# Moving one split weight tile from the second interaction layer to the first, and running the perceptron once per block

### What does this kernel compute?

```python
def _L0_rec_ref(hash_x, W0, W1):
    x0 = hash_x                                   # (B, 39, 16)
    B, F0, D = x0.shape
    z0 = jnp.einsum('bid,bjd->bdij', x0, x0).reshape(B, D, F0 * F0)
    cur0 = jax.nn.relu(jnp.einsum('bdk,kl->bld', z0, W0))       # 128 channels
    next_h, direct0 = jnp.split(cur0, 2, axis=1)
    z1 = jnp.einsum('bid,bjd->bdij', x0, next_h).reshape(B, D, F0 * next_h.shape[1])
    cur1 = jax.nn.relu(jnp.einsum('bdk,kl->bld', z1, W1))
    return jnp.sum(jnp.concatenate([direct0, cur1], axis=1), axis=-1)

z = _L0_rec_ref(e, L0_rec_W0, L0_rec_W1)
h = jnp.concatenate([z, dense_ctx], axis=1)
h = jnp.maximum(h @ W_top1 + b_top1, 0.0)
h = jnp.maximum(h @ W_top2 + b_top2, 0.0)
y = h @ W_top3
```

### Which lines change?

The split counts become `SPLIT0, SPLIT1 = [2, 1], [2, 2, 2, 2]`: in each half and bank the third L1 group has two split tiles instead of three, and the second L0 group one instead of none. Every slab now has a split, so the separate semaphore for `high` falls away and ScalarE waits on `used`, which is signalled after a slab's last product. The perceptron takes the 128 columns of one block, in every block from the second, with its three layers behind slabs 4, 6 and 9.

```diff
-SPLIT0, SPLIT1 = [2, 0], [2, 2, 3, 2]
-MOST = 3
+SPLIT0, SPLIT1 = [2, 1], [2, 2, 2, 2]
+MOST = 2
...
-            def round_high(slabs, i, n, k):
+            def round_high(slabs, i, n):
...
                 act.wait_ge(made, n + i + 1)
-                if not (isinstance(at, int) and at < HIGHS):
-                    act.wait_ge(high_used, at + 1 - HIGHS)
+                if not (isinstance(n, int) and n + i < HIGHS):
+                    act.wait_ge(used, n + i + 1 - HIGHS)
...
-                    if i == 14 and turn is not None:
+                    if i == 11 and turn is not None:
                         score(turn, cols, at)
-                    if i == 20 and turn is not None:
+                    if i == 15 and turn is not None:
                         act.wait_ge(y_stored, 16 * (turn + 1))
...
             body(0)
-            body(1)
+            body(1, turn=0, cols=slice(0, PART), at=0)
             with act.Fori(1, PAIRS - 1) as g:
-                body(2 * g, turn=g - 1, at=(g - 1) * PAIR)
-                body(2 * g + 1)
+                body(2 * g, turn=2 * g - 1, cols=slice(PART, PAIR), at=g * PAIR - PART)
+                body(2 * g + 1, turn=2 * g, cols=slice(0, PART), at=g * PAIR)
...
-                        if c == 0:
-                            last.then_inc(high_used, 1)
                 last.then_inc(used, 1)
...
                     if turn is not None:
-                        if i == 3:
-                            mlp1(turn, cols, blocks)
+                        if i == 4:
+                            mlp1(turn, cols, contexts)
                         if i == 6:
                             mlp2(turn, cols)
-                        if i == 12:
+                        if i == 9:
                             mlp3(turn, cols)
-                        if i == 18:
+                        if i == 14:
                             pe.wait_ge(y_ready, turn + 1)
...
             body(0, more_x=1)
-            body(1, more_x=2, odd=True)
+            body(1, 0, 1, more_x=2, odd=True)
             with pe.Fori(1, PAIRS - 1) as g:
-                body(2 * g, g - 1, blocks=2 * g, more_x=g + 1)
-                body(2 * g + 1, more_x=g + 2, odd=True)
+                body(2 * g, 2 * g - 1, g, more_x=g + 1)
+                body(2 * g + 1, 2 * g, g + 1, more_x=g + 2, odd=True)
```

More of the change, by code:

```diff
@@ L83 @@
 K_BLOCK, K_AHEAD = splits(BLOCK), splits(PROLOGUE) + splits(FIRST) - splits(BLOCK)
-assert all(len(slabs) % SLOTS == splits(slabs) % HIGHS == 0 for slabs in (PROLOGUE, FIRST, BLOCK))
+assert all(len(slabs) % SLOTS == len(slabs) % HIGHS == 0 and splits(slabs) == len(slabs) for slabs in (PROLOGUE, FIRST, BLOCK))
 TCH = 5
@@ L190, in cin_kernel @@
         low_made = sem("low_made")
-        high_used = sem("high_used")
         next_h_ready = sem("next_h_ready")
@@ L339, in body @@
                 if context is not None:
-                    pair, at = context
-                    if not fixed(pair, 0):
-                        sp.wait_ge(m1_done, pair)
+                    turns, at = context
+                    if not fixed(turns, 0):
+                        sp.wait_ge(m1_done, turns)
                     sp.dma_start(feat_b[HALF:, :], ctx_t[:, bass.ds(at, PAIR)]).then_inc(context_in, 16)
@@ L360, in _ @@
             with sp.Fori(1, PAIRS - 1) as g:
-                body(2 * g, context=(g, sp.snap(g * PAIR)))
+                body(2 * g, context=(sp.snap(2 * g), sp.snap(g * PAIR)))
                 body(2 * g + 1)
-            body(BLOCKS - 2, more_x=False, context=(PAIRS - 1, BATCH - PAIR))
+            body(BLOCKS - 2, more_x=False, context=(BLOCKS - 2, BATCH - PAIR))
             body(BLOCKS - 1, more_x=False, more_h=False)
@@ L456, in hidden1 @@
                                                 bias=b1_sb[:, m:m + 1])
-                    if fixed(turn, PAIRS):
+                    if fixed(turn, BLOCKS - 1):
                         last.then_inc(last_hid1, 1)
-                if not fixed(turn, PAIRS):
+                if not fixed(turn, BLOCKS - 1):
                     last.then_inc(hid1_ready, 1)
@@ L473, in score @@
                 act.dma_start(out[:, bass.ds(at, cols.stop - cols.start)], y_now[:, cols]).then_inc(y_stored, 16)
-            def round_high(slabs, i, n, k):
+            def round_high(slabs, i, n):
                 slab = slabs[i]
-                at = k + splits(slabs[:i])
                 slot, part = i % SLOTS, splits(slabs[:i]) % HIGHS
@@ L490, in _, with body @@
                 if slab.split:
-                    round_high(PROLOGUE, i, 0, 0)
+                    round_high(PROLOGUE, i, 0)
             relu0(0, 0, N0, True)
             act.wait_ge(weights_in, 16 * 8)
-            def body(b, more_x=True, more_h=True, turn=None, cols=slice(0, PAIR), at=None):
+            def body(b, more_x=True, more_h=True, turn=None, cols=None, at=None):
                 slabs, steps = slabs_of(b), steps_of(b)
@@ L499, in body @@
                     if slab.split:
-                        round_high(slabs, i, slab_at(b, 0), split_at(b))
+                        round_high(slabs, i, slab_at(b, 0))
                     if i == steps.relu0_odd:
@@ L522, in _ @@
             body(0)
-            body(1)
+            body(1, turn=0, cols=slice(0, PART), at=0)
             with act.Fori(1, PAIRS - 1) as g:
-                body(2 * g, turn=g - 1, at=(g - 1) * PAIR)
-                body(2 * g + 1)
[L527 to L533, removed]
+                body(2 * g, turn=2 * g - 1, cols=slice(PART, PAIR), at=g * PAIR - PART)
+                body(2 * g + 1, turn=2 * g, cols=slice(0, PART), at=g * PAIR)
+            body(BLOCKS - 2, more_x=False, turn=BLOCKS - 3, cols=slice(PART, PAIR), at=BATCH - PAIR - PART)
+            body(BLOCKS - 1, more_x=False, more_h=False, turn=BLOCKS - 2, cols=slice(0, PART), at=BATCH - PAIR)
+            hidden1(BLOCKS - 1, slice(PART, PAIR))
+            hidden2(BLOCKS - 1, slice(PART, PAIR))
+            score(BLOCKS - 1, slice(PART, PAIR), BATCH - PART)
+            act.wait_ge(y_stored, 16 * BLOCKS)
         @block.vector
@@ L594, in sum_direct, with join_direct @@
                                         ALU.add).then_inc(direct_summed, 1)
-            def join_direct(b, at, pairs, odd):
+            def join_direct(b, at):
                 dve.wait_ge(dsum_odd_ready, b + 1)
-                if not odd and not fixed(pairs, 0):
-                    dve.wait_ge(m1_done, pairs)
+                if not (fixed(b, 0) or fixed(b, 1)):
+                    dve.wait_ge(m1_done, b - 1)
                 nc.vector.tensor_tensor(feat_b[0:HALF, at:at + PART], dsum[0:HALF, :], dsum_odd,
@@ L619, in quarter_cur1, with sum_cur1 @@
                                         ALU.add).then_inc(cur1_quarter, 1)
-            def sum_cur1(b, at, pairs, odd):
+            def sum_cur1(b, at):
                 dve.wait_ge(cur1_quarter, b + 1)
-                if not odd and not fixed(pairs, 0):
-                    dve.wait_ge(m1_done, pairs)
+                if not fixed(b, 0):
+                    dve.wait_ge(m1_done, b)
                 nc.vector.tensor_tensor(feat_a[:, at:at + PART], cur1[:, 0:128], cur1[:, 128:256],
@@ L630, in _ @@
             dve.wait_ge(w0_ready, 1)
-            at = PAIRS0.index(PARTED0[0])
-            w0_parted = w0_sb[:, at:at + len(PARTED0), :]
             dve.wait_ge(w1_in, 16)
-            nc.vector.tensor_copy(w0_high[:, :, :], w0_parted).then_inc(weights_high, 1)
+            for i, pair in enumerate(PARTED0):
+                nc.vector.tensor_copy(w0_high[:, i, :], w0_sb[:, PAIRS0.index(pair), :]).then_inc(weights_high, 1)
             nc.vector.tensor_copy(w1_high[:, :, :], w1s_sb).then_inc(weights_high, 1)
-            dve.wait_ge(weights_high, 2)
-            nc.vector.tensor_tensor(w0_low[:, :, :], w0_parted, w0_high[:, :, :].bitcast(fp32),
-                                    ALU.subtract).then_inc(weights_low, 1)
+            dve.wait_ge(weights_high, len(PARTED0) + 1)
+            for i, pair in enumerate(PARTED0):
+                nc.vector.tensor_tensor(w0_low[:, i, :], w0_sb[:, PAIRS0.index(pair), :],
+                                        w0_high[:, i, :].bitcast(fp32), ALU.subtract).then_inc(weights_low, 1)
             nc.vector.tensor_tensor(w1_low[:, :, :], w1s_sb, w1_high[:, :, :].bitcast(fp32),
                                     ALU.subtract).then_inc(weights_low, 1)
-            dve.wait_ge(weights_low, 2)
+            dve.wait_ge(weights_low, len(PARTED0) + 1)
             for i, slab in enumerate(PROLOGUE):
@@ L673, in add_last, with body @@
                                             ALU.add).then_inc(feat_a_ready, 1)
-            def body(b, pair, more_h=True, odd=False):
+            def body(b, more_h=True, odd=False):
                 slabs, steps = slabs_of(b), steps_of(b)
@@ L705, in body @@
                         if i == 3:
-                            sum_cur1(b - 1, PART - at, pair if odd else pair - 1, not odd)
```

(37 more changed lines are left out.)

### Where does the old version spend its time?

The page is one execution under the profiler, slowest core; times in us unless marked ns, Lnnn a source line. Parts: engine busy times, 40 slices in busy tenths (PEclk is TensorE's granted clock), DMA queues, the critical chain, the costliest instruction groups (busy, mean ns, idle before and its releaser), DMA issues.

```text
span 1602.3 us, 15424 instructions
## 1 busy us (share of the span) xinstructions
PE 1472.6 (92%) x4564; PEld 841.5 (53%) x4564; DVE 1430.1 (89%) x1096; ACT 487.8 (30%) x515; POOL 1013.9 (63%) x642
## 2 busy tenths in 40 slices
PE   0168999999999999999999999999999999999999
PEld 0034555565555555565555655555555655556555
DVE  0157999989999899999999899998999899998995
ACT  0012333333333333233333323333333332323232
POOL 7778888888888778686868868686786830000000
PEclk9979999999999999999999999999999999999999
DMA  3576878967777767676786777767766666785520
GB/s 96 111 174 158 191 173 193 219 157 171 171 170 165 186 169 167 164 169 154 173 188 171 165 169 161 179 163 174 178 162 171 154 169 160 177 201 133 118 59 0
DMA packets 113401, 255.68 MB, mean 160 GB/s; under 512 B 23862, under 2 KB 54303, under 8 KB 113346
## 3 DMA queue, kind: packets, MB, share of 16 engines
q1 hardware_dynamic: 92912, 249.68, 63.1%
q0 software_dynamic: 20416, 5.43, 4.0%
q10 hardware_dynamic: 18, 0.01, 0.0%
HBM read 236.40 MB, written 18.62 MB: 159 GB/s over the span
## 4 chain that ended last, share of the span: by engine, by line
PE 67%; DVE 18%; issue 8%; POOL 2%; DMA 2%; SPq 1%; ACT 0%; DVEq 0%; POOLq 0%; ACTq 0%
PE acc L759 39%; DVE prod L551 9%; PE acc L769 9%; PE acc L765 8%; PE acc L766 8%; DVE low L562 6%; POOL emb L370 2%; PE ps_m L793 2%; DMA shift_x<-x_dram 1%; DVE cur L608 1%; SPq L246 1%; PE ps_m L783 1%; PE ps_m L785 1%; DVE cur L613 1%; PE ps_m L800 0%
## 5 line engine op out<-in xcount | busy, mean ns | idle before, releaser
L370 POOL DMA_INDIRECT emb<-in_tbl,ids_now x624 | 1005.5, 1611 | 282.2 <-issue 187.1
L759 PE MATMUL acc<-prod,w_sb 128*128 128x512 f32 (+1 forms) x2048 | 939.5, 596 | 30.3 <-DVE prod L545 15.5
L551 DVE TENSOR_TENSOR prod<-tile_x,tile_h 128x1280 f32<-128x1280 f32 x512 | 737.3, 1483 | 59.5 <-PE acc L769 34.4
L485 ACT ACTIVATE high<-prod 128x1024 fp32r<-128x1024 f32 (+2 forms) x320 | 365.8, 1143 | 963.7 <-PE acc L769 679.7
L759 PEld LDWEIGHTS acc<-prod,w_sb 128*128 128x128 f32 (+1 forms) x2048 | 387.8, 191 | 399.5 <-issue 358.7
L562 DVE TENSOR_TENSOR low<-prod,high 128x1024 fp32r<-128x1024 f32 (+2 forms) x320 | 423.3, 1323 | 1.5 <-ACT high L485 1.5
L765 PE MATMUL acc<-high,w_high 128*128 128x512 f32 (+1 forms) x704 | 407.1, 578 | 0.0
L545 DVE TENSOR_TENSOR prod<-shift_x 117x2048 f32<-117x2048 f32 (+1 forms) x128 | 258.1, 2017 | 90.5 <-DMA shift_x<-x_dram 63.3
L766 PE MATMUL acc<-high,w_low 128*128 128x512 f32 (+1 forms) x704 | 277.5, 394 | 0.0
L769 PE MATMUL acc<-low,w_high 128*128 128x512 f32 (+1 forms) x704 | 223.5, 406 | 43.5 <-DVE low L562 42.8
L765 PEld LDWEIGHTS acc<-high,w_high 128*128 128x128 f32 (+1 forms) x704 | 133.5, 190 | 94.6 <-issue 73.1
(11 more groups left out here) (49 smaller groups left out, 188.7 us busy)
## 6 DMA issues: line engine op xcount, KB each, us to landing
tile_x<-x_dram SPq DMA_DIRECT2D x160, 512.0 KB, 8.5
shift_x<-x_dram SPq DMA_DIRECT2D x465, 156.0 KB
tile_h<-h_dram SPq DMA_DIRECT2D x128, 512.0 KB, 11.0
emb<-in_tbl,ids_now POOLq DMA_INDIRECT x624, 2.3
h_dram<-next_h SPq DMA_DIRECT2D x32, 256.0 KB, 5.6
x_dram<-emb_t SPq DMA_DIRECT2D x30, 256.0 KB, 2.5
shift_x<-x_dram SPq DMA_DIRECT2D x30, 78.0 KB
x_dram<-emb_t SPq DMA_DIRECT2D x32, 56.0 KB, 2.2
```

The source lines that it names most:

```text
L370: nc.gpsimd.indirect_dma_start(out=emb[:, p, f * DIM:(f + 1) * DIM], out_offset=None, in_=tables[f], in_offset=bass.IndirectOffsetOnAxis(a ...
L485: nc.scalar.activation(high[0:rows, part, 0:slab.split, :], prod[0:rows, slot, tiles, :], ACT.Copy).then_inc(high_made, 1)
L551: last = nc.vector.tensor_tensor(prod[:, slot, :, piece:piece + PIECE], tiles[:, :, cols], h[:, u:u + 1, cols].broadcast_to([PART, XT, PIE ...
L759: last = nc.tensor.matmul(acc, w, prod[0:rows, slot, c, :], start=slab.first and c == 0, stop=slab.last and not slab.split and c == many - 1)
```

### How long did it take before?

| | |
|---|---|
| median of 3 runs | 1608.24 us (1606.85 to 1610.12) |
| the profiled execution's own time | 1604.09 us |
| its span | 1602.3 us |
| TensorE matmul busy | 1472.6 us (92%) |
| VectorE busy | 1430.1 us (89%) |
| ScalarE busy | 487.8 us (30%) |
| GpSimd busy | 1013.9 us (63%) |
| granted TensorE clock, mean | 0.99 |
| TensorE busy, 200 to 1500 us | 1274.57 of 1300 us |
| VectorE busy, 200 to 1500 us | 1244.41 of 1300 us |

### What was expected?

TensorE was taken to set the pace, idle in the steady part only waiting for VectorE's `low`. Waits of 3.0 against 2.4 us over 15 blocks (+9 us) and half-width perceptron products (+2 us) gave 1618 us, between 1603 and 1627.

### Faster or slower?

Run time stayed within half a per cent, up by 0.37%.

| | before | after |
|---|---|---|
| median, 13 runs each | 1607.59 us (1603.06 to 1610.82) | 1613.21 us (1610.43 to 1616.74) |
| ratio after / before, 95% interval | | 1.0037 [1.0026, 1.0048] |
| span of the profiled execution | 1602.3 us | 1613.7 us |
| TensorE / VectorE busy | 92% / 89% | 92% / 89% |

A forecast was written before the change was run, and what follows sets the result against it.

The forecast's parts named there:

- main term: TensorE's waits for `low`: 3.0 us a block against 2.4, over 15 blocks +9 us.
- A new wait of 1.1 us at the seam, from the added subtraction: Seam into a new block: `low` there at 776.7, TensorE wants it at about 775.6; 1.1 us, every block.
- The subtraction stands badly there: Seam into a new block: VectorE makes the added one-tile subtraction (0.68 us) behind the second slab's product, causing the 1.1 us wait.
- Further waits of 0.8, 0.3, 0.2 and 0.5 us; 3.0 us a block against 2.4, 9 us over the run: After the seam: VectorE's chain comes 0.6 us later, so these waits follow, 0.5 us at the fifth slab; +9 us.
- The perceptron's first layer stands behind the fifth slab (slab 4), too late to cover its wait: New block's first slabs: the first layer comes too late to cover the waits of 0.8, 0.3, 0.2 and 0.5 us.
- Half-width products: 2 us over the run: Perceptron on TensorE: half-width products cost 2 x 1.95 instead of 3.61 us for sixteen, part drain counted twice; +2 us.
- The way to 1594 us: Seam: VectorE early enough hides the added subtraction; three-tile waits vanish, 7 blocks times 2.3 us, 1594 us; faster given 0.12.
- the forecast's five terms: Waits from the seam to the fifth slab: 1.1, about 0.8, 0.3, 0.2 and 0.5 us, summed as 3.0 us a block.

### Why was the prediction nearly right, and where its size was off?

The prediction said: slower, 1618 us, between 1603 and 1627. Measured: 1613.21 against 1607.59 us, ratio 1.0037 [1.0026, 1.0048]. The direction held, and the places of the waits did; the forecast loss of 10 us was nearly twice the measured one, and its main term was five times too large.

**The main cause.** In the steady part TensorE sets the pace, and it waits for the rounding remainder `low` from VectorE. At each seam into a new block VectorE runs one chain without a gap: products, subtractions and the small sums that reduce the block before. The change saves waits and pays them back at the seam. It shortens the three-tile subtractions, whose waits of 1.36 and 0.90 us had come only in blocks without the perceptron; of these, 1.18 us a block on average with a later one of 0.11 us, 0.44 us are left in every block. The wait at a new block's first slab falls from 1.00 to 0.70 us. But the added subtraction, 0.69 us in the chain in front of TensorE's need, brings a new wait of 1.16 us in every block. That leaves 0.12 us of waits more a block, 2.58 against 2.46. The half-width perceptron products add 0.21 us. So blocks of 90.47 and 95.64 us, 93.06 us on average, became blocks of 93.38 us; over 14 of them that is 4.8 us, 2.9 by the perceptron and 1.7 by the waits, and the end of the run took 1.4 us more. That the chain at the seam is what TensorE waits for, a run shows in which most of the small sums are left out and all else is as in the changed kernel: a block took 91.64 us and the run 1586.21 us.

**A new wait of 1.1 us at the seam, from the added subtraction.** Right: 1.16 us. It comes because VectorE has the new block's second product ahead of that subtraction: with the subtraction moved ahead of the product, this wait was gone.

**The subtraction stands badly there.** Wrong as a cause. With that one subtraction moved ahead of the first small sum and the second product, the next wait grew from 0.70 to 1.98 us; nine of thirteen blocks stayed at 93.4 us, and the run took 1617.19 us. The chain has the same length in either order.

**Further waits of 0.8, 0.3, 0.2 and 0.5 us; 3.0 us a block against 2.4, 9 us over the run.** This is the mis-sized term: it came to 0.12 us a block and 1.7 us. The further waits are 0.70, 0.21, 0.07 and 0.44 us, each some 0.1 us less (the forecast's five terms add up to 2.9, written as 3.0). After a wait the late product takes 0.34 us until the next starts, where 0.23 us is usual (784.13 to 784.47 us in the trace after). There are five waits a block after and five on average before, so with this slow start the loss is 3.1 us after and 3.0 before. The forecast laid VectorE's chain against times of an undelayed TensorE, so its 3.0 us, as far as its working shows, contained the 0.11 us behind each wait; the 2.4 us, read from the rows of before, did not. Like was not compared with like. That the forecast still had the right direction is in part luck: what was left of its main term would have been under a third of the measured loss.

**The perceptron's first layer stands behind the fifth slab (slab 4), too late to cover its wait.** Right, and it decides whether the change costs anything. With that layer behind slab 3 instead of 4, same products, the wait of 0.44 us was gone, a block took 92.84 us and the run 1604.38 us, ratio to before 0.9989 [0.9976, 1.0001].

**Half-width products: 2 us over the run.** A little low: 4.19 instead of 3.98 us a block, 3 us over 15 blocks. In the sum above they are the larger part of the loss. They are not what alone makes the change slower: with the split alone, and the perceptron left for a pair of blocks, the steady blocks still grew, to 93.5 us on average, and with the same products but the first layer one slab earlier they shrank to 92.84 us.

**The way to 1594 us**, if VectorE entered the seam early enough: it cannot come early. It has four product slots and stood idle for 0.73 us in front of the new block's first product, waiting for TensorE to free one (1.35 us before the change, row below). Whatever lead it gains before is lost at that wait, and the chain starts from there in every block.

```profile
768.12 2.89 DVE L551 TENSOR_TENSOR prod<-tile_x,tile_h 128x1280 f32<-128x1280 f32 x2 [1.35 <-PE acc L769]
```

**The two halves do not add up.** The split alone made the steady block 0.5 us longer (that run took 1629.4 us, some 15 us of it one late gather), the perceptron alone 0.3 us (1611.05 us, ratio 1.0032 [1.0013, 1.0050]), both together 0.34 us. They act on the same waits: what the shortened subtraction saves at slabs 4 and 5, the perceptron in front of or behind these slabs covers as well.

### What carries over to other kernels?

Where two engines are within a few per cent of each other, follow the chain of the second one through each seam, from the last place where it waits for the first, and lay it against the first one's need; work added there can cost up to its full length, in whatever order it stands (here 1.8 us less of it made a block 1.74 us shorter). Work that only the first engine does (here the perceptron) is worth most in front of the slab whose input is late, so its place by one slab can matter more than its cost. And count lost time the same way on both sides of a comparison.

### What did the runs show of the hardware?

GpSimd's gathers can stand for very long beside a VectorE that runs without a gap. With the split alone, in the half block in which VectorE had no small sums and no marked wait, one gather took 43.77 us in GpSimd's timeline, where most take 1 to 3 us; so it was in five blocks of that trace:

```profile
460.10 43.77 POOL L369 DMA_INDIRECT emb<-in_tbl,ids_now  x1 [0.30 <-issue]
504.17 1.39 POOL L369 DMA_INDIRECT emb<-in_tbl,ids_now  x1 [0.30 <-issue]
```

Over those 44 us VectorE made some thirty products and subtractions, all with two operands in SBUF, each starting as the one before ended. In the kernels before and after the longest gather of a steady block took 12 to 15 us and ended close to where VectorE waited for TensorE: 843.87 to 858.47 us in the kernel before, with VectorE idle for 0.94 us until 858.58. In these traces every gather of over 5 us in the steady part ended 0.81 to 0.83 us after the end of the VectorE instruction in front of a pause. For the gathers of 43.77 us that pause is tiny: VectorE's rows overlap by 0.03 to 0.055 us there, elsewhere in that stretch by 0.07.

The Trainium skill ("SBUF — State Buffer", the section on the two separate sides) says that a VectorE instruction with two SBUF inputs and a GpSimd instruction that reads SBUF exclude each other, for the length of an instruction. The gather reads its row numbers, `ids_now`, from SBUF. The rows fit the exclusion, but not its length: the gather did not get in between thirty instructions, and the measurement decides. Other gathers, of 1 to 3 us, do pass without a marked gap of VectorE, at the seam between the small sums and elsewhere between products and subtractions (1.89, 2.50 and 3.03 us from 451.75 us on, in the trace of the split alone). Why those pass, and whether VectorE is the cause of the long ones, no run tried; only the times speak for it.
